# Opening and step order of a gated attention and ternary feed-forward block

**Profile.** One profiled execution on the slowest core, in us unless ns is written; L12 is line 12 of the kernel. 1 busy time (PEld: TensorE's weight loads), 2 busy tenths in 40 slices (PEclk: granted clock), 3 DMA queues, 4 the chain that ended last, 5 costly groups with the idle time before them and its releaser, 6 DMA issues.

```text
span 667.5 us, 18342 instructions
## 1 busy us (share of the span) xinstructions
PE 581.0 (87%) x6517; PEld 342.6 (51%) x6596; DVE 540.1 (81%) x1144; ACT 453.7 (68%) x926; POOL 122.1 (18%) x266
## 2 busy tenths in 40 slices
PE   7583658898999989898999989898999989899896
PEld 4351434655555555555555555555555555646443
DVE  3489567897888979798888979797889989797964
ACT  4465869766684867667684867667685867768562
POOL 1256131112020202012020202112020202112100
PEclk9586779998998999899998999898999999999998
DMA  8884305040130405041130405041140405020000
GB/s 313 300 287 149 129 1 175 2 171 22 55 138 16 174 0 190 0 136 54 64 125 16 174 0 190 0 146 44 41 148 16 174 0 190 1 81 17 17 33 31
DMA packets 45169, 63.73 MB, mean 95 GB/s; under 512 B 1872, under 2 KB 26704, under 8 KB 45136
## 3 DMA queue, kind: packets, MB, share of 16 engines
q1 hardware_dynamic: 45136, 63.30, 27.3%
HBM read 54.77 MB, written 8.52 MB: 95 GB/s over the span
## 4 chain that ended last, share of the span: by engine, by line
PE 61%; DVE 13%; ACT 12%; issue 8%; DMA 5%; DVEq 1%; SPq 1%; POOL 0%; ACTq 0%; POOLq 0%
PE ub L1086 14%; PE gb L1086 14%; PE yb L1112 12%; PE ab L1120 5%; PE tp L1133 5%; PE ab L1100 4%; DMA stage<-in_w_up 2%; ACT hq L544 2%; DVE ssq L884 2%; ACT dmat L570 2%; PE ab L1121 2%; DVE q L823 2%; DMA max_rows<-mrow 1%; ACT dmat L564 1%; DVE ysq L899 1%
## 5 line engine op out<-in xcount | busy, mean ns | idle before, releaser
L524 ACT ACTIVATE relu<-gb 128x512 f32<-128x512 f32 x128 | 75.5, 590 | 101.9 <-PE gb L1086 101.5
L1086 PE MATMUL gb<-wgT,xqT 128*128 128x512 bf16 x479 | 131.8, 394 | 7.0 <-issue 5.3
L1086 PE MATMUL ub<-wuT,xqT 128*128 128x512 bf16 x498 | 135.5, 395 | 2.5 <-DVE stage L756 1.8
L1112 PE MATMUL yb<-wdT,stage 128*128 128x512 bf16 x483 | 115.4, 381 | 4.3 <-issue 2.2
L756 DVE TENSOR_TENSOR stage<-relu,ub 128x512 f32<-128x512 f32 x128 | 87.0, 680 | 19.1 <-ACT relu L526 11.4
L1086 PEld LDWEIGHTS ub<-wuT,xqT 128*128 128x128 bf16 x512 | 52.0, 102 | 65.1 <-issue 9.3
L526 ACT ACTIVATE relu<-relu 128x512 f32<-128x512 f32 x128 | 80.7, 631 | 4.1
L1120 PE MATMUL ab<-qT,cT 64*128 64x256 f32 x256 | 55.2, 446 | 27.7 <-DVE dmat L863 27.7
L1086 PEld LDWEIGHTS gb<-wgT,xqT 128*128 128x128 bf16 x512 | 47.1, 102 | 52.1 <-issue 5.7
L863 DVE SCALAR_TENSOR_TENSOR dmat<-ab,dmat 128x384 f32<-128x384 f32 x128 | 65.4, 551 | 9.4 <-PE ab L1121 6.3
L1112 PEld LDWEIGHTS yb<-wdT,stage 128*128 128x128 bf16 x512 | 47.1, 98 | 50.1 <-issue 3.1
(11 more groups left out here) (110 smaller groups left out, 886.3 us busy)
## 6 DMA issues: line engine op xcount, KB each, us to landing
dmat<-max_rows SPq DMA_DIRECT2D x16, 1024.0 KB, 5.1
values<-in_ctx_v SPq DMA_DIRECT2D x16, 520.0 KB, 7.7
xs<-in_x SPq DMA_DIRECT2D x16, 512.0 KB, 6.0
cT<-in_ctx_t SPq DMA_DIRECT2D x16, 512.0 KB, 6.9
out<-stage SPq DMA_DIRECT2D x32, 256.0 KB, 2.0
stage<-in_w_gate SPq DMA_DIRECT2D x4, 1024.0 KB, 13.6
stage<-in_w_up SPq DMA_DIRECT2D x4, 1024.0 KB, 11.2
stage<-in_w_down SPq DMA_DIRECT2D x4, 1024.0 KB, 5.3
```

The lines of the kernel that those rows point to most:

```text
L524: nc.scalar.activation(relu[:, c % 2, :], gb[c % 2][:, :], ACT.Relu).then_inc(g_free, 1)
L1086: last = nc.tensor.matmul(bank[c % 2][:, :], xqT[par][:, t, d, :], w[:, d, c * CH:(c + 1) * CH], start=(d == 0), stop=(d == KD - 1))
L1112: done = nc.tensor.matmul(yb[:, :], hqT[:, c, :], wdT[:, c, :], start=(c == 0), stop=(c == KF - 1))
```

**Timings so far.**

- median of 3 runs: 664.43 us (663.75 to 667.57)
- profiled execution: its own time, its span: 669.24 us, 667.5 us
- TensorE busy: 581.0 us (87%)
- VectorE busy: 540.1 us (81%)
- ScalarE busy: 453.7 us (68%)
- GpSimd busy: 122.1 us (18%)
- mean granted TensorE clock: 0.946 of full speed
- memory read, written: 54.77 MB, 8.52 MB
- stretch from 60 to 104 us, about step 0: ScalarE nearly always busy; TensorE 4.25 us busy from 70 to 80 us
- a later step: about 38.3 us, TensorE some 35.3 us of it busy

**Reference program.**

```
x = x + tanh(g_xattn) * xattn(layernorm(x), ctx, ctx)
x = x + tanh(g_ffn) * ffn(layernorm(x))

xattn, per batch and head:
    log_D[t, s] = cs[t+1] - cs[s+1] + ig[s]  for s <= t, else -inf   # cs: cumulative sum of log_sigmoid(fg)
    max_log_D = max over s;  D = exp(log_D - max_log_D)
    C = (q @ k.T / sqrt(64)) * D
    h = C / (max(|sum C|, exp(-max_log_D)) + 1e-6) @ v
    h * rsqrt(mean(h * h) + 1e-6)

ffn:
    weight_quant(w) = clip(round(w / m), -1, 1) * m,  m = mean(|w|) of the whole matrix
    g, u = act_quant(x) @ weight_quant(w_gate).T, act_quant(x) @ weight_quant(w_up).T
    act_quant(square(relu(g)) * u) @ weight_quant(w_down).T
```

**Modification.** The opening: the maxima of batch 0 are spread over the partitions by TensorE products with a one-hot matrix into the banks of the chunks, instead of by the store and the broadcast load; its exponentials read those banks. The loads are reordered (a `w_gate` piece between the keys of the two batches, `w_down` pieces around the load of batch 2), batch 0's second norm stands ahead of the totals of `w_up`, and two of the four `w_up` pieces are rounded in step 0. ScalarE, VectorE and GpSimd share magnitudes and scaling in another way. In each step, the first norm of batch m moves behind the products of heads 6 and 7, its reciprocal root moves ahead of the high half of the hidden rounding, and the logarithm of the forget gate moves ahead of the scaling of the heads.

```diff
 SyncE, opening
-            for n in range(2):
-                keys(n, n)
-            weights(0, w_gate, 0, 4)
+            keys(0, 0)
+            weights(0, w_gate, 0, 1)
+            keys(1, 1)
+            weights(0, w_gate, 1, 2)
             padded_values(0, 0)
-            spread_max(0, 0)
+            weights(0, w_gate, 2, 4)
             weights(1, w_up, 0, 4)
             padded_values(1, 1)
             spread_max(1, 1)
-            weights(2, w_down, 0, 4)
+            weights(2, w_down, 0, 2)
             load(2, 0)
+            weights(2, w_down, 2, 4)
...
 ScalarE, opening
+            def first_exponentials(p):
+
+                act.wait_ge(rows_spread, p + 1)
+                for e in range(2):
+                    hd = 2 * p + e
+                    nc.scalar.activation(dmat[:, hd, 2, :], spread_rows[p][:, e * S + P:(e + 1) * S], ACT.Exp,
+                                         bias=a[0][:, 1, hd:hd + 1], scale=-1.0).then_inc(e_low, 1)
+                for e in range(2):
+                    hd = 2 * p + e
+                    last = nc.scalar.activation(dmat[:, hd, 0:2, :].rearrange("p c s -> p (c s)"),
+                                                spread_rows[p][:, e * S:(e + 1) * S], ACT.Exp,
+                                                bias=a[0][:, 0, hd:hd + 1], scale=-1.0)
+                last.then_inc(e_done, 1)
...
 ScalarE, step
+                if m is not None:
+                    attention_rstd(m)
                 if prev:
                     quantise_high(b - 1, 1)
                 else:
-                    magnitudes(2, 2, 6)
-                if m is not None:
-                    attention_rstd(m)
+                    magnitudes(2, 2, 7)
                 relu_square(b, 0, 2)
...
+                if m is not None:
+                    forget_gate(m)
                 if n is not None:
                     head_rms(n)
-                if m is not None:
-                    forget_gate(m)
                 if third:
-                    scale_weight(2, 2)
                     scale_weight(2, 3)
...
 VectorE, opening
+            normaliser(0, 0)
+            head_squares(0)
+            mean_squares(0)
             dve.wait_ge(enm_ready, 1)
             negated_max(1)
...
+            dve.wait_ge(tanh_done, 1)
+            scale_heads(0)
+            residual(0, 0)
+            dve.wait_ge(post_step, POST_K)
+            nc.vector.tensor_tensor(x2[0][:, 1, :], yo[:, 1, :], xs[0][:, 1, :], ALU.add).then_inc(x2_ready[1], 1)
+            token_stats(0, 0)
+            token_centres(0, 0)
             weight_scale(1)
...
             quantise_tokens(0)
-            for i in range(4):
-                round_weight(i)
+            round_weight(0)
+            round_weight(1)
...
 VectorE, step
+                if not prev:
+                    round_weight(2)
                 hidden(b, 0, 0)
                 if m is not None:
                     attention_stats(m, par)
                 if n is not None:
                     weigh(n, 2)
                     weigh(n, 3)
+                if not prev:
+                    round_weight(3)
                 hidden(b, 0, 1)
-                if m is not None:
-                    attention_norm(m, par)
                 if n is not None:
                     weigh(n, 4)
                     weigh(n, 5)
+                if not prev:
+                    magnitudes(2, 3)
                 hidden(b, 0, 2)
                 if n is not None:
                     weigh(n, 6)
                     weigh(n, 7)
+                if m is not None:
+                    attention_norm(m, par)
                 hidden_max(b, 0, 0)
...
                 if m is not None:
                     gates_in(m)
                 if n is not None:
+                    mean_squares(n)
+                if m is not None:
+                    log_forget(m)
+                if n is not None:
                     scale_heads(n)
-                if m is not None:
-                    log_forget(m)
                 if prev:
                     output(b - 1, 1, npar)
...
 TensorE, opening
+            def spread_max(p):
+
+                for e in range(2):
+                    hd = 2 * p + e
+                    done = nc.tensor.matmul(spread_rows[p][:, e * S:(e + 1) * S], pick[:, hd * P:(hd + 1) * P], mrow[:, :],
+                                            start=True, stop=True)
+                done.then_inc(rows_spread, 1)
...
             q_columns(1, 1)
+            pe.wait_ge(tp_free, gate_use(0, A_ROWS) + 1)
+            for p in range(NP):
+                spread_max(p)
             max_columns(0)
             gate_products(1, 1, 0, T * 2 * KD)
-            keep_warm(4)
-            cumulative_sum(1)
-            keep_warm(1)
-            a_rows(1, 1)
             scores(0, 0, 0)
             scores(0, 1, 0)
...
             heads_out(0, 3, 0)
-            keep_warm(6)
+            weight_total(0)
+            cumulative_sum(1)
+            a_rows(1, 1)
+            keep_warm(12, ub[1])
+            max_columns(1)
+            keep_warm(16, ub[1])
             weight_total(1)
-            keep_warm(24)
+            keep_warm(16, ub[1])
             token_columns(0)
```

More of the change, by code:

```diff
@@ L148, in gated_block @@
         hq = [sb(f"hq{t}", [P, FF], F16) for t in range(T)]
+        pick = hq[0][0:NH, :].bitcast(F32)
         gb = [psum(f"gb{i}", [P, CH], F32) for i in range(2)]
@@ L156, in gated_block @@
         abh = [ab[i][:, :].bitcast(F16) for i in range(2)]
+        spread_rows = [gb[0], gb[1], ub[0], ub[1]]
         w_in = [[sem(f"w_in{m}_{i}") for i in range(4)] for m in range(3)]
@@ L165, in gated_block @@
         w_scaled = [sem(f"w_scaled{m}") for m in range(3)]
+        w_scaled_here = sem("w_scaled_here")
         w_low = sem("w_low")
@@ L181, in gated_block @@
         gate_act = sem("gate_act")
+        rows_spread = sem("rows_spread")
         max_stored = sem("max_stored")
@@ L237, in row_order @@
         def row_order():
-            uses = [("gate", m, i) for m in range(2) for i in range(4)] + [("head", 0, p) for p in range(NP)]
+            uses = [("gate", 0, i) for i in range(4)] + [("gate", 1, GATES)] + [("head", 0, p) for p in range(NP)]
+            uses += [("gate", 1, i) for i in range(1, 4)]
             for b, n, m in STEPS:
@@ L358, in spread_max @@
                 sp.dma_start(max_rows[par], mrow[:, :]).then_inc(max_stored, 16)
-                sp.wait_ge(max_stored, 16 * m + 16)
+                sp.wait_ge(max_stored, 16 * m)
                 alone(sp, sp_passed)
-                if not at(m, 0):
-                    sp.wait_ge(tp_full, FULL * (head_use(m - 1, NP - 1) + 1))
-                    alone(sp, sp_passed)
+                sp.wait_ge(tp_full, FULL * (head_use(m - 1, NP - 1) + 1))
+                alone(sp, sp_passed)
                 sp.dma_start(dmat[:, :, 0:2, :],
@@ L409, in _ @@
             nc.gpsimd.memset(minus_magic[:, :], -MAGIC32).then_inc(consts, 1)
-            gp.wait_ge(consts, 9)
+            nc.gpsimd.memset(pick[:, :], 0.0).then_inc(consts, 1)
+            gp.wait_ge(consts, 10)
             nc.gpsimd.affine_select(out=upper[:, :], in_=upper[:, :], compare_op=ALU.is_ge, fill=0.0,
@@ L413, in _ @@
             nc.gpsimd.tensor_copy(identh[:, :], ident[:, :]).then_inc(consts, 1)
+            by_head = pick[:, :].rearrange("p (h c) -> p h c", h=NH)
+            nc.gpsimd.affine_select(out=by_head, in_=by_head, compare_op=ALU.not_equal, fill=1.0,
+                                    base=0, pattern=[[-1, NH], [0, P]], channel_multiplier=1).then_inc(consts, 1)
             gp.wait_ge(small_ready, 16)
@@ L459, in hidden_factor @@
                 nc.gpsimd.tensor_scalar(dq[:, t:t + 1], hm1[:, t:t + 1], wprod[:, 2:3], 0.0, ALU.mult, ALU.add).then_inc(dq_ready, 1)
[L461 to L468, removed]
+            for p in range(NP):
+                masks(0, p)
+            for i in range(4):
+                scale_weight(0, i)
             scale_weight(1, 0)
-            residual(0, 0)
+            token_factor(0, 0)
             for i in range(1, 4):
                 scale_weight(1, i)
-            token_factor(0, 0)
             masks(1, 0)
@@ L483, in step @@
                     scale_weight(2, 1)
+                    scale_weight(2, 2)
                 hidden_factor(b, 0)
@@ L510, in scale_weight, with sign_weight @@
                 w = weight_piece(m, i)
-                nc.scalar.activation(w, w, ACT.Copy, scale=winv[:, m:m + 1], bias=MAGIC32).then_inc(w_scaled[m], 1)
-            def sign_weight(m, i, scaled):
-                act.wait_ge(w_scaled[m], scaled)
+                nc.scalar.activation(w, w, ACT.Copy, scale=winv[:, m:m + 1], bias=MAGIC32).then_inc(w_scaled_here, 1)
+            def sign_weight(m, i):
+                if m == 2 and i == 3:
+                    act.wait_ge(w_scaled_here, 1)
+                else:
+                    act.wait_ge(w_scaled[m], i + 1)
```

(95 more changed lines are left out.)

**Predicted.** The opening was taken as bound by a serial chain, the later steps by TensorE with short waits for VectorE. 664.4 less 12 (opening and step 0) less 30 (13 steps) gave about 622 us, range 606 to 644.

**Effect.** Run time went down by 3.3%.

| | before | after |
|---|---|---|
| median | 666.0 us (663.75 to 668.22, 4 runs) | 645.66 us (638.27 to 647.15, 4 runs) |
| ratio | | 0.9673, 95% interval 0.9588 to 0.9757 |
| profiled execution, span | 669.24 us, 667.5 us | 647.15 us, 645.4 us |
| TensorE, VectorE, ScalarE, GpSimd busy | 581.0, 540.1, 453.7, 122.1 us | 590.0, 533.0, 452.8, 134.7 us |
| mean granted TensorE clock | 0.946 | 0.963 |

The change made the kernel faster by 3.3%, less than forecast, and the time lies just above the range (606 to 644 us). The first four executions were 638.27, 644.73, 646.6 and 647.15 us. What this difference is made of is part of what follows.

A forecast was written before the change was run, and what follows sets the result against it.

The forecast's parts named there:

- The main cause of the gain: Steps: VectorE's wait for the first norm's root delays heads 4 and 5; TensorE waits 1.4 us, then gets a lower clock.
- the 1.6 us that the prediction had taken for the low clock: Steps: after TensorE's first wait the granted clock is 0.66 over 4.8 us, 1.6 us lost.
- upper bound of 4.0 us per step: Steps: at most 4.0 us go, from TensorE waits of 1.4 and 1.0 us and 1.6 us of low clock.
- The size per step: Steps: 2.3 us gained in each of 13 steps, 30 us, as VectorE, 33 us busy of 38.3, keeps some.
- a new wait for the copy of the cumulative sum: Steps: a likely new wait for that copy, behind the head scaling; no size given.
- 12 us from the opening and step 0: Opening and step 0: 12 us gained in all, with the first relu about 12 us earlier than 66.16 us.
- 5 us had been forecast: Opening: w_up loads land some 5 us earlier without the store's wait and the 1 MB broadcast load.
- well before the weights are in: Opening: batch 0's weighing ends well before the weights are in; no size given.
- meant to run under the loads: Opening: batch 0's norm, run before only after the w_up loads, now runs under the weights' loads.
- the end of the path: Opening: behind the w_up total only scaling, quantising and two roundings stay, so the first relu comes about 12 us earlier.
- about 4 us had been forecast for ScalarE: Step 0, ScalarE-bound: sheds one magnitude and one scaling, about 4 us, but gains two roundings on VectorE.

**Why the prediction was wrong.**

**The main cause of the gain was seen rightly.** The prediction said that VectorE's first norm of batch m, which waits for a root on ScalarE, holds up the products of heads 4 and 5, that TensorE waits for those and then gets a lower clock, and that the reordering removes both. With only that norm moved behind the products of heads 6 and 7, and its root moved ahead of the rounding, the kernel took 642.8 us against 666.86 us before (ratio 0.9634, 0.9595 to 0.9673): this is the main cause of the faster kernel. The norm and its root were moved together, and no run separates them. The step, measured on TensorE from one transposition of the running maxima to the next, fell from 37.5 us on average (38.25 us with a window of granted clock near 0.66, 36.62 us without) to 35.63 us. The two lengths of before differ by 1.63 us, which is the 1.6 us that the prediction had taken for the low clock. But its upper bound of 4.0 us per step counted the low clock in every step: TensorE waited 1.4 us in each of 13 steps, and the clock fell behind that wait in six of them, so that it cost 0.75 us per step on average. The Trainium skill ("TensorE: Matmul & The Clock Gate", "What's actually happening") says that the gate knows two states, 1.2 and 2.4 GHz, and that idleness brings back the lower one; the traces agree in this, 0.50 of full speed being the lowest that any of these windows shows, in the kernel after right behind 4.75 us in which TensorE did nothing.

**The size per step came out right, in part by luck.** Forecast were 2.3 us per step, 30 us in all, with a new wait for the copy of the cumulative sum behind the scaling of the heads. The 2.3 us were taken as a share of at most 4.0 us, without a sum of their own (and VectorE, put at 33 us busy per step, is busy for 32.3 us in a window of one). With all the reordering of the steps and the opening of before the kernel took 637.9 us against 666.86 us (ratio 0.9565), its steps 35.22 us, 2.3 us under the average of before: waits of 2.4 us and 0.75 us of low clock went, and the new wait came, 0.9 us per step. It took back most of what moving the forget logarithm removed: that part alone brought only 0.4 us per step. In the profile after, the 13 step lengths were 28.3 us shorter in all once one stalled step is set aside.

**The step that failed: 12 us from the opening and step 0.** With the new opening alone no gain was measured: five executions took 662.1 to 671.72 us and five 674.12 to 678.62 us, against 666.86 us before (ratio of the lower five 1.0019, 0.9965 to 1.0072). The first relu, forecast 12 us earlier, came at 65.9 us with the whole change, against 66.1 us before. The loads did end earlier, by 7 us where 5 us had been forecast. After, the load traffic falls off between 33 and 34 us, before between 40 and 41 us, as these two windows show (the last two columns are the DMA share and GB/s); after:

```profile
33.00:34.00 1.00, 1.00 (x25) 0.93 (x26) 1.00 (x2) 0.89 (x4) 0.06 (x1) 1.00 0.35 122
```

before:

```profile
40.00:41.00 1.00, 0.67 (x23) 0.70 (x24) 0.37 (x1) 0.23 (x1) 0.00 (x0) 1.00 0.07 27
```

But the loads held little up. Before, VectorE's weighing of batch 0 (its products of scores and exponentials) ended at 39.3 us and the normaliser (the denominators of the heads) began at 42.8 us, so that the wait for the last piece and its sum were worth 3.5 us. For more the weighing itself had to end earlier. The prediction took for granted that it would end "well before the weights are in" and never costed what replaced the broadcast load; it ended at 35.6 us, behind them. Four things stood in the way, by the trace after:

1. A `w_gate` piece now lies ahead of batch 1's tokens and keys. VectorE takes batch 1's statistics ahead of batch 0's gates, and they began at 11.36 us instead of 9.04: 2.3 us.
2. The eight one-hot products of 256 columns in fp32 held TensorE from 17.3 to 24.4 us. The window:

```profile
17.30:24.40 7.10, 7.10 (x18) 5.45 (x18) 0.00 (x0) 1.95 (x5) 0.77 (x2) 0.50 1.05 386
```

   That is 0.89 us each at half clock. With bf16 operands in their place they took 1.9 us, the first relu came at 61.1 us, and the kernel took 633.58 us (ratio 0.9482, against 0.9515 for the changed kernel; the intervals of the two overlap). The Trainium skill ("FP8 and Floating Point Precision", "TensorE Precision Notes") says that true fp32 takes four passes through the array; by 7.1 against 1.9 us the trace agrees.
3. The weighing ended only 3.7 us earlier than before, and VectorE then took two sums of magnitudes of 2.3 us each and the mean of `w_gate` ahead of the normaliser; before, only one sum still lay between. The normaliser began at 41.8 us, against 42.8 us.
4. The normaliser fell under GpSimd's scaling of `w_gate`, which began at 39.0 us and ran to 46.9 us. The same three instructions on 128x16 elements (timeline of VectorE), after, in batch 0 and in batch 1:

```profile
41.80 1.18 DVE L893 SCALAR_TENSOR_TENSOR nrm<-ysb,enm 128x16 f32<-128x16 f32 x1
43.01 1.93 DVE L896 TENSOR_TENSOR nrm<-nrm,ysb 128x16 f32<-128x16 f32 x1
44.98 1.91 DVE L898 TENSOR_SCALAR nrm<-nrm 128x16 f32<-128x16 f32 x1
...
86.23 0.17 DVE L893 SCALAR_TENSOR_TENSOR nrm<-ysb,enm 128x16 f32<-128x16 f32 x1
86.43 0.19 DVE L896 TENSOR_TENSOR nrm<-nrm,ysb 128x16 f32<-128x16 f32 x1
86.66 0.17 DVE L898 TENSOR_SCALAR nrm<-nrm 128x16 f32<-128x16 f32 x1
```

   and GpSimd meanwhile:

```profile
39.03 7.82 POOL L432 TENSOR_SCALAR stage<-stage,winv 128x2048 f32<-128x2048 f32 x4 [4.33 <-DVE winv L757]
```

   Together they took 5.0 us instead of 0.5, and two of them the length of one scaling (1.98 us) each. The Trainium skill ("SBUF — State Buffer", "SBUF: two separate sides") describes a port pair shared by VectorE and GpSimd that one of them holds for a whole instruction, where VectorE's instruction has two inputs in SBUF or runs in a mode with two ports; the durations agree. So the token norm, meant to run under the loads, ended as late as before: its scale was there at 59.0 us, against 57.9.

Of these, the second was tested on the chip; the other three are read from the trace.

The prediction also had the end of the path wrong. It put VectorE's rounding of `w_up` ahead of the first relu and expected a gain from moving two of the four pieces into step 0. The chain of waits of the kernel before runs over ScalarE there (quantising, the ternary `w_gate`, batch 1's exponentials), which the change left nearly as it was (8.2 us from the token norm's scale to the first relu before, 6.8 us after); the roundings ran beside it on VectorE, from 58.4 to 66.0 us:

```profile
57.93 0.72 ACT xq L610
58.65 1.89 ACT wgT L516
...
61.51 1.89 ACT wgT L516
63.40 0.58 ACT dmat L564 x2
```

Nor did step 0 shed time, of which about 4 us had been forecast for ScalarE against two roundings more on VectorE. With the new opening alone the stretch from the first relu to the transposition of the running maxima in step 0 took 40.4 us, against 39.5 us in the kernel before (one profile each). The work had moved from ScalarE to VectorE. Windows of step 0 (length, busy time of PE, PEld, DVE, ACT, POOL, then PEclk, DMA), before:

```profile
66.00:100.00 34.00, 21.01 (x291) 13.60 (x291) 20.57 (x47) 26.45 (x44) 8.40 (x11) 0.72 0.20 73
```

after:

```profile
66.00:100.00 34.00, 21.77 (x295) 14.12 (x296) 31.99 (x58) 24.56 (x43) 16.46 (x14) 0.80 0.15 53
```

VectorE is busy for 32.0 of 34 us in place of 20.6, ScalarE for 24.6 in place of 26.5; with the new opening alone they are busy for 29.8 and 22.7 us. That VectorE's load is what kept step 0 from becoming shorter is read from these windows and was not tested.

**A second term that no row of before showed: a stall.** In the profiled execution of the changed kernel TensorE stood still for 4.75 us at 182 us, at the start of step 3, and half clock followed; that step took 42.85 instead of 35.22 us. This cost 7.6 us and is what put that execution (647.15 us) above the range. The instruction queues of the page (packets, MB, share) are the lead; after:

```profile
q8 instruction: 29, 0.48, 0.3%
```

before:

```profile
q8 instruction: 20, 0.33, 0.2%
```

Step 3 is the first time that the loop, which holds two steps, returns to its start, and 9 more packets were fetched than in any other profile of this study. The trace says when: 3 of them came from 181 to 188 us and 6 from 188 to 250 us, and no other profile has one between 178 and 250 us. The same line for these two stretches of the profile after:

```profile
q8 instruction: 3, 0.05, 4.6%
...
q8 instruction: 6, 0.10, 0.6%
```

The Trainium skill ("Runtime: NRT & Kernel Launch", "Instruction fetch mechanics") says that a taken branch to instructions no longer held forces a fetch before execution can go on. That fits the moment and the packets, but is argued, not shown: the changed kernel run six more times took 637.83 us (635.4 to 640.46) and its new profile shows neither, and a version with eight warming products fewer ahead of the loop took 637.85 us, without the stall in its profile too. Why it came in that one execution, and whether it was in the two others near 645 us, stays open. Without it the measured time is about 638 us: inside the range, but 16 us above the 622 us, of which the opening's missing 12 us are the larger part; the kernel before itself took 666 to 670 us in these series, not the 664.4 us from which the sum went out.

**What to carry to other kernels.**

A wait at the head of an in-order engine is worth more than its length when the engine behind it loses its clock for it: look at the granted clock in the windows behind each wait, in every step, as here it fell in six of thirteen only. When a transfer is replaced by work on an engine, cost that work at the clock, the precision and the place in the order that it will have, and follow the chain once more to its end; a load that lands 7 us earlier is worth nothing where the order of the engines has no use for it earlier. Two operations each harmless alone (a small VectorE instruction, a long GpSimd one) should not be put into the same stretch of a chain.

**What the hardware showed that was not expected.**

- The same wait of TensorE, 1.4 us in each of 13 steps, was followed by a lower clock in six of them; these steps were 1.63 us longer.
- A VectorE instruction of 0.19 us took 1.93 us beside GpSimd's 1.98 us scalings; VectorE's magnitude sum of 128x2048 kept its 2.28 us there.
- Eight fp32 one-hot products with only 8 rows and 256 columns took 7.1 us at half clock, the same in bf16 1.9 us.
- TensorE stopped once for 4.75 us with no wait shown, at the loop's first return, with 29 instead of 20 instruction packets, the 9 more all between 181 and 250 us; it did not come back in any of the six later profiles.
